# One pool of seven PSUM banks with planned owners, split score groups, and another order within a step

**Profiler page.** The page is one execution under the profiler, slowest core; times in us unless marked ns, Lnnn a source line. Parts: engine busy times, 40 slices in busy tenths (PEclk is TensorE's granted clock), DMA queues, the critical chain, the costliest instruction groups (busy, mean ns, idle before and its releaser), DMA issues.

```text
span 1660.4 us, 27466 instructions
## 1 busy us (share of the span) xinstructions
PE 1442.6 (87%) x10140; PEld 523.5 (32%) x10140; DVE 1223.9 (74%) x2972; ACT 995.1 (60%) x1193; POOL 374.6 (23%) x791
## 2 busy tenths in 40 slices
PE   2688898988898888878999978999999998999495
PEld 1133223323322222322323333433333332344364
DVE  2577778778899988878877767998888897821242
ACT  2136655765577777566577645666877765776031
POOL 5231002511320000150341240023312032012505
PEclk9568989989999999988999988999999998999698
DMA  3533211141130011031013110121031101000000
GB/s 101 144 97 103 44 26 40 28 120 39 26 102 17 13 43 25 21 99 36 17 30 101 39 26 10 25 43 25 4 100 29 39 5 30 3 6 9 23 1 13
DMA packets 61077, 70.63 MB, mean 43 GB/s; under 512 B 18768, under 2 KB 33040, under 8 KB 60944
## 3 DMA queue, kind: packets, MB, share of 16 engines
q1 hardware_dynamic: 60944, 68.90, 16.7%
HBM read 35.97 MB, written 32.77 MB: 41 GB/s over the span
## 4 chain that ended last, share of the span: by engine, by line
PE 66%; DVE 16%; POOL 5%; ACT 5%; issue 4%; SPq 2%; DMA 1%; POOLq 0%; DVEq 0%; ACTq 0%
PE PS L477 21%; PE PS L437 12%; PE PS L453 11%; DVE mx L630 10%; PE PS L562 7%; PE PS L573 7%; PE PS L496 2%; DVE bnst L641 2%; ACT PR L805 2%; PE PS L415 2%; SPq L1057 2%; PE PS L460 1%; PE PS L502 1%; DMA K<-k_st 1%; PE PS L532 1%
## 5 line engine op out<-in xcount | busy, mean ns | idle before, releaser
L805 ACT ACTIVATE PR<-PS 128x1024 f32<-128x1024 f32 (+3 forms) x896 | 816.3, 932 | 412.6 <-PE PS L453 275.7
L630 DVE TENSOR_REDUCE mx<-PS 128x1 f32<-128x512 f32 x1280 | 810.6, 684 | 129.4 <-PE PS L437 128.2
L437 PE MATMUL PS<-K,Q 48*128 48x512 bf16 (+3 forms) x1792 | 449.6, 379 | 108.5 <-DVE mx L630 58.2
L477 PE MATMUL PS<-PR,vsb 128*32 128x512 f32 (+3 forms) x3584 | 456.8, 583 | 3.9 <-ACT OS L814 3.5
L453 PE MATMUL PS<-Q,K 51*128 51x512 bf16 (+3 forms) x1792 | 346.0, 377 | 8.8 <-ACT PR L805 3.8
L627 DVE CUSTOM_DVE_ANT_0 masked<-PS,causal 128x384 bf16<-128x384 f32 (+3 forms) x512 | 228.0, 487 | 101.9 <-PE PS L437 99.7
L453 PEld LDWEIGHTS PS<-Q,K 51*128 51x128 bf16 x1792 | 88.6, 95 | 482.1 <-ACT PR L805 285.1
L437 PEld LDWEIGHTS PS<-K,Q 48*128 48x128 bf16 x1792 | 124.8, 96 | 274.9 <-DVE mx L630 162.7
L898 POOL CAST mparts<-nm 128x32 bf16<-128x32 f32 x32 | 6.8, 212 | 707.4 <-DVE nm L634 707.4
L757 DVE SCALAR_TENSOR_TENSOR acc<-PS,wt,acc 128x128 f32<-128x128 f32 x256 | 77.5, 345 | 103.1 <-PE PS L573 97.9
L573 PE MATMUL PS<-w,hT 128*128 128x128 f32 x1024 | 146.1, 287 | 2.3 <-DVE mx L630 1.9
(11 more groups left out here) (110 smaller groups left out, 861.0 us busy)
## 6 DMA issues: line engine op xcount, KB each, us to landing
q_st<-part SPq DMA_DIRECT2D x48, 256.0 KB, 3.6
k_st<-part SPq DMA_DIRECT2D x48, 256.0 KB, 3.9
Q<-q_st SPq DMA_DIRECT2D x64, 192.0 KB, 3.7
K<-k_st SPq DMA_DIRECT2D x64, 192.0 KB, 4.6
o_st<-OS SPq DMA_DIRECT2D x256, 18.0 KB
oT<-o_st SPq DMA_DIRECT2D x8, 512.0 KB, 4.7
X<-in_L_attn_x_dram SPq DMA_DIRECT2D x4, 512.0 KB, 5.0
out_dram<-acc SPq DMA_DIRECT2D x8, 256.0 KB, 2.3
```

What stands on the lines that cost most here:

```text
L437: nc.tensor.matmul(bank[:, 0:width], q[rows, g, qt * P:(qt + 1) * P], k[rows, g, half * CH:half * CH + width], start=True, stop=True).then ...
L477: ins = nc.tensor.matmul(PS[32 * h:32 * h + 32, AC, o:CH], vsb[j % VRING][:, kt, 9 * head:9 * head + 32], PR[t % PRING][:, h, o:CH], start ...
L630: V.tensor_reduce(top, bank[:, 0:width], AX.X, ALU.max, negate=True).then_inc(narrow_taken, 1)
L805: A.activation(PR[t % PRING][:, 2 * g:2 * g + 2, o:CH], PS[:, bank:bank + 2, o:CH], ACT.Exp).then_inc(wide_taken, 1)
```

**Old kernel.**

| what | value |
|---|---|
| median of 3 executions | 1654.72 us (1653.95 to 1667.47) |
| the profiled execution's own time | 1662.66 us |
| its span | 1660.4 us |
| mean granted clock of TensorE | 0.923 of full |
| TensorE matmuls (PE) busy | 1442.6 us, 87% |
| VectorE (DVE) busy | 1223.9 us, 74% |
| ScalarE (ACT) busy | 995.1 us, 60% |
| GpSimd (POOL) busy | 374.6 us, 23% |
| exponentials, line 805 | 896 instructions, 816.3 us |
| row maxima, line 630 | 1280 instructions, 810.6 us |

**Reference program.**

```python
x = x + layernorm(causal_attn(layernorm(x)))   # softmax(q k' / sqrt(8)) v, layernorm, @ Wo + bo
x = x + layernorm(ffn_layer(layernorm(x)))

def ffn_layer(src):
    x = ln(src + full_attn(src))
    gates = softmax(x @ gW + gb)               # 8 experts, the two largest are kept
    y = sum(w[e] * (relu(x @ W1[e] + b1[e]) @ W2[e] + b2[e]) for e in top2)
    return ln(x + y)
```

**Patch.** The wide and narrow sets become one pool of seven banks (0 to 6); the values bank becomes bank 7. When the program is built, a small model of three clocks (TensorE, ScalarE, VectorE) goes through all products in TensorE's order and gives each one or two banks, those that it expects to be free first. Each product waits for the last holder of each of its banks, whichever engine reads it. A group of transposed scores may get two banks apart, and its exponentials are then taken in two instructions. Projections and H need one bank. The order within a step becomes: first row pair, first group of scores, side piece, second group, second row pair, values. ScalarE takes its side piece between the two groups of exponentials, and VectorE its own between the two pairs of maxima. GpSimd takes the split of the maxima behind its side pieces.

```diff
-WIDE, NARROW = 2, 3
-AC = 4
-NARROW_BANK = 5
+AC = 7
+POOL_BANKS = 7
...
+MAKING = {"xt": 1.0, "yt": 1.0, "ft": 1.0, "q": 1.0, "k": 1.0, "H": 1.0, "v": 1.0, "w": 1.0, "b": 1.0, "S": 1.0,
+          "l": 0.1, "o": 0.5, "lg": 0.6, "wt": 0.1, "max": 0.1}
+READING = {"xt": 1.0, "yt": 1.0, "ft": 1.0, "q": 1.4, "k": 1.4, "H": 0.7, "v": 0.7, "w": 0.7, "b": 0.7, "S": 0.7,
+           "l": 1.0, "o": 0.7, "lg": 0.5, "wt": 0.2, "max": 0.2}
+HANDOVER = 0.4
+APART = 0.2
...
+    def product(self, piece, reader, count, making, reading):
+        no = scalar_no if reader == "scalar" else vector_no
+        no[piece] = len(no)
+        runs = [range(k, k + count) for k in range(POOL_BANKS - count + 1)]
+        first = min(runs, key=lambda run: (max(self.free[k] for k in run), sum(self.free[k] for k in run)))
+        if piece[0] == "T":
+            any_two = sorted(sorted(range(POOL_BANKS), key=lambda k: (self.free[k], k))[:count])
+            at = [max(self.clock["PE"], max(self.free[k] for k in of) + HANDOVER) for of in (first, any_two)]
+            if at[1] + APART < at[0]:
+                first = any_two
+                reading += APART
+        start = max([self.clock["PE"]] + [self.free[k] + HANDOVER for k in first])
+        self.clock["PE"] = start + making
+        self.clock[reader] = max(self.clock[reader], self.clock["PE"] + HANDOVER) + reading
+        HELD[piece] = [self.holder[k] for k in first if self.holder[k] is not None]
+        HOME[piece] = list(first)
+        for k in first:
+            self.free[k], self.holder[k] = self.clock[reader], (reader, no[piece])
...
         def pe_program(pe):
...
+            def new_banks(piece):
+                for reader, no in HELD[piece]:
+                    wait(pe, scalar_taken if reader == "scalar" else vector_taken, no + 1)
+                return HOME[piece]
...
+                if rows:
+                    row_pair(t, 0)
                 if -1 <= t < LAST - 1:
                     scores(t + 1, 0)
-                if rows:
-                    row_pair(t, 0)
-                if 1 <= t <= LAST:
-                    values(t - 1)
-                if -1 <= t < LAST - 1:
-                    scores(t + 1, 1)
-                if rows:
-                    row_pair(t, 2)
                 for piece in side(t):
...
+                if -1 <= t < LAST - 1:
+                    scores(t + 1, 1)
+                if rows:
+                    row_pair(t, 2)
+                if 1 <= t <= LAST:
+                    values(t - 1)
...
         def dve_program(dve):
...
-                    for r in range(4):
+                    for r in range(0, 2):
                         row_max(u, 4 * s + r)
                 for piece in side(t):
...
+                if -LEAD <= t < LAST - LEAD:
+                    u, s = AT[t + LEAD]
+                    for r in range(2, 4):
+                        row_max(u, 4 * s + r)
...
         def act_program(act):
...
-                bank = ready(("T", t, g))
-                A.activation(PR[t % PRING][:, 2 * g:2 * g + 2, o:CH], PS[:, bank:bank + 2, o:CH], ACT.Exp
-                             ).then_inc(wide_taken, 1)
+                ready(("T", t, g))
+                lo, hi = HOME[("T", t, g)]
+                to = PR[t % PRING]
+                if hi == lo + 1:
+                    A.activation(to[:, 2 * g:2 * g + 2, o:CH], PS[:, lo:hi + 1, o:CH], ACT.Exp).then_inc(scalar_taken, 1)
+                else:
+                    A.activation(to[:, 2 * g, o:CH], PS[:, lo, o:CH], ACT.Exp)
+                    A.activation(to[:, 2 * g + 1, o:CH], PS[:, hi, o:CH], ACT.Exp).then_inc(scalar_taken, 1)
...
                 if 0 <= t < LAST:
                     exps(t, 0)
-                    exps(t, 1)
-                if 2 <= t <= LAST + 1 and chunk_end(*AT[t - 2]):
-                    copy_outputs(t - 2)
                 for piece in side(t - 1):
...
+                if 0 <= t < LAST:
+                    exps(t, 1)
+                if 2 <= t <= LAST + 1 and chunk_end(*AT[t - 2]):
+                    copy_outputs(t - 2)
```

More of the change, by code:

```diff
@@ L203, in side, with __init__, work, width_of @@
     return PLAN.side.get(t, ())
-wide_no, narrow_no, ln_no = {}, {}, {}
-WIDE_PIECES = {"xt", "q", "k", "yt", "ft", "H"}
-NARROW_PIECES = {"v", "l", "o", "w", "lg", "wt", "b", "S"}
+scalar_no, vector_no, ln_no, HOME, HELD = {}, {}, {}, {}, {}
+SCALAR_PIECES = {"xt": 2, "q": 1, "k": 1, "yt": 2, "ft": 2, "H": 1}
+VECTOR_PIECES = {"v", "l", "o", "w", "lg", "wt", "b", "S"}
+MAKING = {"xt": 1.0, "yt": 1.0, "ft": 1.0, "q": 1.0, "k": 1.0, "H": 1.0, "v": 1.0, "w": 1.0, "b": 1.0, "S": 1.0,
[4 more added lines that the diff above has]
+APART = 0.2
+class Banks:
+    def __init__(self):
+        self.free = [0.0] * POOL_BANKS
+        self.holder = [None] * POOL_BANKS
+        self.clock = {"PE": 0.0, "scalar": 0.0, "vector": 0.0}
+    def product(self, piece, reader, count, making, reading):
[16 more added lines that the diff above has]
+            self.free[k], self.holder[k] = self.clock[reader], (reader, no[piece])
+    def work(self, engine, cost):
+        self.clock[engine] += cost
+def width_of(t):
+    u, s = AT[t]
+    a = ORDER[u][0]
+    c, kt = STEPS[a][s]
+    return CH - (max(0, kt * P - c * CH) if a == 0 else 0)
+banks = Banks()
 for t_ in range(FIRST, END):
@@ L212 @@
         if ROWS_END[u_] + 2 == t_:
-            narrow_no[("max", u_)] = len(narrow_no)
+            banks.product(("max", u_), "vector", 1, MAKING["max"], READING["max"])
     if -LEAD <= t_ < LAST - LEAD:
         u_, s_ = AT[t_ + LEAD]
-        for r_ in range(4):
-            narrow_no[("row", u_, 4 * s_ + r_)] = len(narrow_no)
+        for r_ in range(0, 2):
+            width_ = ROWSOF[ORDER[u_][0]][4 * s_ + r_][2] / CH
+            banks.product(("row", u_, 4 * s_ + r_), "vector", 1, 0.11 * width_, 0.1 + 0.53 * width_)
     if -1 <= t_ < LAST - 1:
-        for g_ in range(2):
-            wide_no[("T", t_ + 1, g_)] = len(wide_no)
+        banks.product(("T", t_ + 1, 0), "scalar", 2, 0.25 * width_of(t_ + 1) / CH, 0.2 + 0.73 * width_of(t_ + 1) / CH)
     for piece_ in side(t_):
[L222 to L226, removed]
-            ln_no[piece_] = len(ln_no)
+        stage_ = piece_[2]
+        if stage_ in SCALAR_PIECES:
+            banks.product(piece_, "scalar", SCALAR_PIECES[stage_], MAKING[stage_], READING[stage_])
+        elif stage_ in VECTOR_PIECES:
+            banks.product(piece_, "vector", 1, MAKING[stage_], READING[stage_])
+        elif stage_.startswith("ln"):
+            ln_no[piece_] = len(ln_no)
+            banks.work("vector", 2.3 if len(piece_) == 3 else 1.2)
+    if -1 <= t_ < LAST - 1:
+        banks.product(("T", t_ + 1, 1), "scalar", 2, 0.25 * width_of(t_ + 1) / CH, 0.2 + 0.73 * width_of(t_ + 1) / CH)
+    if -LEAD <= t_ < LAST - LEAD:
+        u_, s_ = AT[t_ + LEAD]
+        for r_ in range(2, 4):
+            width_ = ROWSOF[ORDER[u_][0]][4 * s_ + r_][2] / CH
+            banks.product(("row", u_, 4 * s_ + r_), "vector", 1, 0.11 * width_, 0.1 + 0.53 * width_)
+    if 1 <= t_ <= LAST:
+        banks.work("PE", 1.0 * width_of(t_ - 1) / CH)
 def sandwich(nc, x_d, wq1, bq1, wk1, bk1, wv1, bv1, lng1, lnb1, wo1, bo1,
@@ L363, in sandwich, with pair, halves @@
         LOADED = [16 * len(part) for part in loads]
-        def narrow_bank(no):
-            return NARROW_BANK + no % NARROW
         def narrow(piece):
[L369 to L375, removed]
+            return PS[:, HOME[piece][0], :]
+        def pair(piece):
+            return PS[:, HOME[piece][0]:HOME[piece][1] + 1, :]
+        def halves(x):
+            return x[:, :].rearrange("p (c n) -> p c n", c=2)
         def spread(x):
@@ L452, in scores @@
                     rows = slice(64 * hp, 64 * hp + ROWS + MROWS)
-                    ins = nc.tensor.matmul(PS[:, bank + hp, o:CH], k[rows, g, kt * P:(kt + 1) * P],
+                    ins = nc.tensor.matmul(PS[:, of[hp], o:CH], k[rows, g, kt * P:(kt + 1) * P],
                                            q[rows, g, c * CH + o:(c + 1) * CH],
@@ L459, in scores @@
                             rows = slice(64 * hp, 64 * hp + 64)
-                            ins = nc.tensor.matmul(PS[:, bank + hp, o:o + P], part[rows, 0, :],
+                            ins = nc.tensor.matmul(PS[:, of[hp], o:o + P], part[rows, 0, :],
                                                    part[rows, 1, :], start=False, stop=part is upper)
-                ins.then_inc(wide_ready, 1)
+                ins.then_inc(scalar_ready, 1)
             def values(t):
@@ L493, in project @@
                     wait(pe, weights_loaded[a], LOADED[a])
-                    wait(pe, wide_taken, wide_no[("prep", j, "xt")] + 1)
+                    wait(pe, scalar_taken, scalar_no[("prep", j, "xt")] + 1)
                     w = (wq_s if stage == "q" else wk_s)[a]
-                    nc.tensor.matmul(PS[:, new_wide(piece), :], w[:, :], xT[:, c * CH:(c + 1) * CH],
```

(25 more changed lines are left out.)

122 lines of the change are left out of this document (58 added, 64 removed).

**Forecast.** TensorE's own work was taken to bound most steps, VectorE those without a side piece. From 1654.7 us, 25 off for bank waits, 0 for the order and 3 added for split reads gave 1633 us, range 1602 to 1668.

**Outcome.** New time over old: 0.9523, so faster.

The kernel takes 1577.99 us (median of 4, 1572.89 to 1583.6) against 1654.34 us before (4 executions), a ratio of 0.9523 with a 95% interval of 0.9462 to 0.9585. The profiled execution took 1580.87 us, with a span of 1578.6 us. The profiled one of the kernel before, at 1662.66 us, lies 8 us above its median, so the two profiles differ by 81.9 us where the medians differ by 76.4.

The account below looks back on a forecast made before the run.

Parts of the forecast that it names:

- the term at 0: New order within the step: spreads ScalarE's reads but leaves TensorE's sum of work, counted as 0 us.
- the pool's term: Shared banks: 25 us won from TensorE's waits for banks, less 3 us for the split read.
- What can be won lies in TensorE's 120.5 idle us: TensorE, 120 to 1500 us: no matmul is removed, so only 120.5 us of idle time can be won.
- The waits that banks explain are 74.3 us: TensorE's row scores waiting for VectorE's banks, 58.2 + 11.5 us, plus 4.6 us behind expert sums; a third won, 25 us.
- The new order counts 0: Values behind both row pairs, side piece between score groups: TensorE's sum stays, so 0 us.
- An earlier product does not make VectorE faster where it is the limit: Steps bound by VectorE, those without a side piece: earlier row products bring no speed there; no separate size given.
- The groups of scores keep wanting four banks: Pool of seven banks: scores still want four a step, limiting the gain to a third of 74.3 us.
- The split read costs 0.17 us a group and 3 us in the end: ScalarE's exponentials in two parts: 119 us on all 685 full groups, mostly absorbed by idle time, 3 us counted.
- The strongest way to slower: Banks VectorE frees late stop scores and values on TensorE: 37 us more, 1692 us; over 1 per cent slower 0.13.
- Start and tail stay: The start and the tail after 1500 us hang on chains of normalisation and loads and stay unchanged.

**Why the prediction was wrong.**

The direction was right, the size was not: 1633 us forecast, with 1602 as the lower end, and 1578 us measured. The main cause of the measured outcome is two gains of like size. The new order within the step, alone on fixed banks, gave 2.5% (1617.96 us). The pool with groups allowed apart, alone in the old order, gave 2.5% (1618.99 us). Both ratios are against the kernel before in the same round, 1660.45 us; against its 1654.34 us in the round of the whole change they are 36.4 and 35.4 us. Together they gave 4.8% (76.4 us). The forecast had 0 us for the order and 22 us for the pool: the term at 0 is the step that missed by most, and the pool's term was too small because it was sought in TensorE's idle time alone.

- *What can be won lies in TensorE's 120.5 idle us between 120 and 1500 us, not in its 1259.5 busy us.* This step failed first in the argument. TensorE's busy time fell by 49.0 us over the whole span with the same matmuls, its idle time by 32.8. The two matmuls of a row pair work on different halves of the array, side by side, in 0.38 us. When the second waits long enough for a bank the two no longer overlap, and both their durations count as busy: in the kernel with the new order alone such a pair took 0.90 us, about 0.77 of it busy (two durations of 0.38 to 0.39). In the kernel before, 349 of 896 second ones came over 0.1 us late, by 183.5 us in all; after the change 212, by 91.3 us. The row matmuls' busy time fell from 449.6 to 405.1 us. The pool is what wins here: alone, in the old order, it took 43.2 us off TensorE's busy time and left its idle time as it was (217.8 and 217.4 us). The Trainium skill, in TensorEngine Tiling (Array Packing), under "Gotcha 1: PSUM Pressure", says that row tiles write to different PSUM banks and so raise the pressure on them. The trace agrees: with both banks free a pair ran in 0.38 us, with the second bank late in 0.90 us.
- *The waits that banks explain are 74.3 us, and a third of them, 25 us, is won.* The 25 us, less 3 us for the split read, were the forecast of what the pool brings; alone in the old order it brought 35.4 us. The rows used for it were read rightly, but the idle time of the matmuls leaves out what a late second matmul costs inside busy time.
- *The new order counts 0.* This was the largest miss: alone it brought 36.4 us. In a step of full width without a side piece (projection, output or expert piece), the fourth row product waited for VectorE to free one of three banks, and the values and a group of scores stood between it and the next row product. Those pieces add up to 2.71 us a step, while VectorE's own four reads need 2.48 us. With row pair, scores, scores, row pair, values in that order, only the values are left in between, and VectorE has no gap. The new order alone took the 185 steps without a side piece from 527.5 to 474.7 us, and VectorE's idle time in them from 92.0 to 45.3 us. Moving only the values behind both row pairs left the full-width step at 2.71 us with VectorE's gap in it, because in a steady run of such steps that is the old order turned round; the same move together with the second group of scores ahead of that pair, on TensorE alone, gave 2.49 us.
- *An earlier product does not make VectorE faster where it is the limit.* True of VectorE, but it was not at its limit there: it idled 0.22 us in each steady full-width step for want of a product. And steps without a side piece were 185 of 447, which the prediction never counted.
- *The groups of scores keep wanting four banks, and the pool has the same seven, so a row product gains a bank only now and then.* In steps without a side piece this held: the pool in the old order kept the 0.22 us gap. In steps with a side piece it did not: shared ownership took them from 889.9 to 857.4 us even with every group of scores in neighbouring banks.
- *The split read costs 0.17 us a group and 3 us in the end, and brings nothing by itself.* It cost about 0.05 us a group, 12.5 us of ScalarE's busy time over 251 groups, since the second part overlaps the first. And it brought something: with the new order and the pool but groups always together the kernel took 1609.35 us, 31 us more than the full change, and the scores waited 60.5 us for banks in place of 32.2.
- *The strongest way to slower: a fixed plan hands scores a bank that VectorE frees late.* Such waits exist (12.8 us in the kernel after) but are small beside what is gained.
- *Start and tail stay.* They nearly did: 117.1 to 113.3 us before the first values product, 126.0 to 125.1 us after the last.

The mean granted clock of TensorE was 0.923 in the profile before and 0.937 in the one after, shares of its 2.4 GHz level, and the 512-wide values matmul took 628 and 619 ns on average. Whether that is an effect of denser work or comes beside it, no run separates. But it is not the main cause: at the same mean clock of 0.933, executions of the kernel before took 1651.37 and 1652.9 us and one of the kernel after 1583.6 us.

What else stays open: the loop was laid out for full width only, and how the pool wins its time in steps with a side piece is argued from the counts of late second matmuls (121 before, 28 with the pool in the old order and groups together), not from a loop of its own. Why letting groups lie apart is worth 1.8 per cent under the new order and only 0.7 under the old (there with overlapping intervals) was not tried, nor was a plan with other costs in its model, or GpSimd's new order by itself.

**What to carry to other kernels.**

Where an engine takes its program in order and a ring of buffers is short, write down one steady step as a loop: the reader's time until it frees a buffer, and everything that the producer must issue between the product that waits and the next one that the same reader wants. Compare that with the reader's own work; here 0.22 us of a 2.71 us step lay in it, and VectorE's busy share of the windows (77 to 86 per cent) did not show where. And a rotation of an order gives the same loop: judge a reordering by its cycle, not by what stands between two pieces on the page.

**What the hardware showed that was not expected.**

- A pair of 512-wide bf16 matmuls on two halves of the array took 0.38 us together, and 0.90 us when the second one waited for its bank, about 0.77 us of it counted as busy. Busy time of TensorE is not a floor when its matmuls can run side by side.
- Two 512-wide exponentials in a row (601 ns each) cost ScalarE 0.05 us more than one of 1024 (1027 ns), not the 0.17 us that the sum of their durations says: the pair took 1.09 us from start to end.
- The order of work inside a step, with the same products and the same fixed banks, moved the kernel from 1618 us (new order on all engines) to 1654 (old), 1720 (side piece last on TensorE) and 1785 us (values behind both row pairs).
